# Placing the operands of the matrix products at chosen distances modulo 512 bytes

### What does this kernel compute?

```
shared = new_gelu(xf @ Wfc_s + bfc_s) @ Wproj_s + bproj_s
probs = jax.nn.softmax(xf @ Wr, axis=-1)
topk_p, topk_i = jax.lax.top_k(probs, TOP_K)          # TOP_K = 2
topk_p = topk_p / jnp.sum(topk_p, axis=-1, keepdims=True)
gate = gate.at[jnp.arange(N)[:, None], topk_i].add(topk_p)
for e in range(N_EXPERTS):                             # 8
    h = new_gelu(xf @ Wfc[e] + bfc[e]) @ Wproj[e] + bproj[e]
    routed = routed + h * gate[:, e:e + 1]
...
x = x + jnp.tanh(g_xattn[0]) * xattn(layernorm(x), ctx, mask)
x = x + jnp.tanh(g_ffn[0]) * (shared + routed)(layernorm(x))
```

### What was edited?

`placed` allocates a buffer that begins at a multiple of 512 bytes, with a pad in front of the operand. The turned rows and `ht` get a pad of 0, `fc` 128 bytes, the two slots of `pj` 256 and 480, and `wq` 96. The rows of all these operands are multiples of 512 bytes, so the distance between the two operands of a product is the same modulo 512 for all its pieces. No instruction, wait or order is changed; other buffers move as a consequence.

```diff
+ROW = 512
+FC_OVER, PJ_OVER, WQ_OVER = 128, (256, 480), 96
...
+        def placed(name, k, n, over, stack=ctx):
+            pad = over // 4
+            whole = stack.enter_context(nc.sbuf_tensor(name, [P, pad + k * n], FP32R, align_bytes=ROW))
+            return whole[:, pad:].rearrange("p (k n) -> p k n", k=k)
...
-        y1t_hi = xt_hi = sb("rows_turned_hi", [P, KC, BN], FP32R)
-        y1t_lo = xt_lo = sb("rows_turned_lo", [P, KC, BN], FP32R)
+        y1t_hi = xt_hi = placed("rows_turned_hi", KC, BN, 0)
+        y1t_lo = xt_lo = placed("rows_turned_lo", KC, BN, 0)
...
-        wq_hi = att_sb("wq_hi", [P, KC, D], FP32R)
-        wq_lo = att_sb("wq_lo", [P, KC, D], FP32R)
+        wq_hi = placed("wq_hi", KC, D, WQ_OVER, attention)
+        wq_lo = placed("wq_lo", KC, D, WQ_OVER, attention)
...
-        fc_hi = sb("fc_hi", [P, KC, HID], FP32R)
-        fc_lo = sb("fc_lo", [P, KC, HID], FP32R)
+        fc_hi = placed("fc_hi", KC, HID, FC_OVER)
+        fc_lo = placed("fc_lo", KC, HID, FC_OVER)
...
-        pj_hi, pj_lo = [sb("pj_hi_0", [P, HC, D], FP32R)], [sb("pj_lo_0", [P, HC, D], FP32R)]
+        pj_hi, pj_lo = [placed("pj_hi_0", HC, D, PJ_OVER[0])], [placed("pj_lo_0", HC, D, PJ_OVER[0])]
...
-        ht_hi = sb("ht_hi", [P, HC, BN], FP32R)
-        ht_lo = sb("ht_lo", [P, HC, BN], FP32R)
+        ht_hi = placed("ht_hi", HC, BN, 0)
+        ht_lo = placed("ht_lo", HC, BN, 0)
...
-        pj_hi.append(sb("pj_hi_1", [P, HC, D], FP32R))
-        pj_lo.append(sb("pj_lo_1", [P, HC, D], FP32R))
+        pj_hi.append(placed("pj_hi_1", HC, D, PJ_OVER[1]))
+        pj_lo.append(placed("pj_lo_1", HC, D, PJ_OVER[1]))
```

### What did one profiled run look like?

One profiled execution on the slowest core, in us unless ns is written; L12 is line 12 of the kernel. 1 busy time (PEld: TensorE's weight loads), 2 busy tenths in 40 slices (PEclk: granted clock), 3 DMA queues, 4 the chain that ended last, 5 costly groups with the idle time before them and its releaser, 6 DMA issues.

```text
span 602.9 us, 14085 instructions
## 1 busy us (share of the span) xinstructions
PE 562.7 (93%) x4557; PEld 520.0 (86%) x4557; DVE 486.7 (81%) x1062; ACT 379.0 (63%) x1143; POOL 161.7 (27%) x186
## 2 busy tenths in 40 slices
PE   5889899899998979899999999999999999999993
PEld 4677677677776759899999999999999999999993
DVE  3767767677687688967899989989998998998588
ACT  2668786777787862225577767757766775776230
POOL 2211000000010012002345535544553554452100
PEclk9979999999999998899999999999999999999998
DMA  8670000061001011071577676667657767761462
GB/s 228 193 213 38 19 1 20 14 198 49 0 18 34 4 36 37 18 278 38 179 244 253 188 236 224 213 216 213 245 185 234 235 207 214 219 221 37 138 202 96
DMA packets 68263, 84.95 MB, mean 141 GB/s; under 512 B 10182, under 2 KB 59206, under 8 KB 68102
## 3 DMA queue, kind: packets, MB, share of 16 engines
q1 hardware_dynamic: 63813, 74.30, 38.4%
q0 software_dynamic: 4416, 10.24, 5.8%
HBM read 73.19 MB, written 13.16 MB: 143 GB/s over the span
## 4 chain that ended last, share of the span: by engine, by line
PE 60%; issue 31%; DVE 7%; POOL 1%; ACT 0%; POOLq 0%; ACTq 0%; DVEq 0%
PE scores L837 20%; PE products_pv L851 15%; PE turned L851 14%; PE turned L837 7%; PE turned L823 2%; DVE X L1527 1%; POOL kb L567 1%; PE turned L680 1%; PE misc L898 1%; POOL rstd L559 0%; DVE negmax L1136 0%; DVE pj_lo L1306 0%; PE turned L669 0%; DVE top_i L1380 0%; DVE ht_lo L1327 0%
## 5 line engine op out<-in xcount | busy, mean ns | idle before, releaser
L946 ACT ACTIVATE prob<-scores,negmax 128x154 f32<-128x154 f32 x256 | 96.9, 396 | 41.9 <-DVE negmax L1136 41.6
L1039 ACT ACTIVATE h_f<-scores,b_now 128x256 f32<-128x256 f32 x186 | 78.1, 472 | 59.4 <-PE scores L837 39.7
L837 PE MATMUL scores<-rows_turned_hi,fc_hi 128*128 128x256 f32 x372 | 103.9, 279 | 0.0
L837 PE MATMUL scores<-rows_turned_hi,fc_lo 128*128 128x256 f32 x372 | 103.6, 278 | 0.0
L837 PE MATMUL scores<-rows_turned_lo,fc_hi 128*128 128x256 f32 x372 | 103.5, 278 | 0.0
L976 ACT ACTIVATE pj_hi<-raw_pj 128x512 fp32r<-128x512 f32 x100 | 60.2, 627 | 68.7 <-PE turned L851 68.7
L1327 DVE TENSOR_TENSOR ht_lo<-h_f,ht_hi 128x512 fp32r<-128x512 f32 x124 | 85.5, 690 | 3.4
L1136 DVE TENSOR_REDUCE negmax<-scores 128x3 f32<-128x462 f32 (+1 forms) x96 | 55.2, 581 | 32.1 <-PE scores L700 31.3
L851 PE MATMUL products_pv<-pj_hi,ht_hi 128*128 128x256 f32 x248 | 73.7, 297 | 2.5 <-DVE ht_lo L1327 2.5
L592 POOL DMA_INDIRECT rows<-x_rows,src_row x46 | 51.6, 1123 | 75.3 <-issue 47.1
L851 PE MATMUL products_pv<-pj_lo,ht_hi 128*128 128x256 f32 x248 | 71.0, 286 | 0.0
(11 more groups left out here) (189 smaller groups left out, 1494.9 us busy)
## 6 DMA issues: line engine op xcount, KB each, us to landing
raw_pj<-in_L_ffn_Wproj_dram SPq DMA_DIRECT2D x46, 512.0 KB, 5.0
raw_fc<-in_L_ffn_Wfc_dram SPq DMA_DIRECT2D x23, 1024.0 KB, 4.9
v_blocks<-zeros SPq DMA_DIRECT2D x4, 640.0 KB, 8.0
vs<-v_blocks SPq DMA_DIRECT2D x4, 640.0 KB, 4.6
z_of_choice<-z_rows SPq DMA_DIRECT2D x4, 640.0 KB, 7.6
X<-in_x_dram SPq DMA_DIRECT2D x8, 256.0 KB, 5.4
x_rows<-y SPq DMA_DIRECT2D x8, 256.0 KB, 2.2
raw_fc<-in_L_ffn_Wfc_s_dram SPq DMA_DIRECT2D x2, 1024.0 KB
```

The source lines that it names most:

```text
L837: last = mm(h_bank[p][:, c * BN:(c + 1) * BN], w[:, k, hid], xx[:, k, :], start=k == 0 and i == 0, stop=k == KC - 1 and i == 2)
L946: last = A(prob[:, n, h * KV:(h + 1) * KV], s_bank[u % S_BANKS][:, (h - h0) * KV:(h - h0 + 1) * KV], ACT.Exp, bias=negmax[:, par, j, hf, h ...
L1039: last = A(h_f[:, p, c, :], h_bank[p][:, c * BN:(c + 1) * BN], ACT.Gelu_apprx_tanh, bias=b1_now[:, par, 2 * p + c:2 * p + c + 1])
```

### How long did it take before?

| | |
|---|---|
| median of 3 runs | 606.21 us (605.21 to 606.51) |
| profiled execution, time / span | 604.62 / 602.9 us |
| mean granted TensorE clock | 0.985 |
| busy: PE, PEld, DVE, ACT, POOL | 562.7, 520.0, 486.7, 379.0, 161.7 us |
| first layer (L837): matmuls, three groups into `scores` | 103.9, 103.6, 103.5 us busy, 372 each |
| second layer (L851): matmuls into `products_pv` | 73.7, 71.0, 70.9 us busy, 248 each |
| second layer (L851): matmuls into `turned` | 70.3, 70.3, 70.2 us busy, 248 each |

### Faster or slower?

Change in run time: +1.0%.

The changed kernel took 611.38 us (median of five runs, 610.55 to 614.81) against 605.88 us for the kernel before on the same chip. The ratio, worked out from all runs and not from the two medians, is 1.0103, with a 95% interval from 1.0071 to 1.0134. By the medians the kernel is slower by 5.5 us.

A forecast was written before the change was run, and what follows sets the result against it. The prediction took TensorE to bound the kernel where the routed blocks run; 4.4 ns off each of 2976 matmuls, 13 us in all, was to bring 606 us to 593.0 us, with a range from 577 to 607 us.

The forecast's parts named there:

- TensorE bounds the stretch, and only its pace can change the time: In the routed blocks: TensorE busy for all of both 100 us windows, VectorE 90.03 and 88.92 us; only matmul pace pays.
- The pace depends on which operands are read, so placement matters: In both layers: 3 ns between two equal shapes hints that the excess per matmul depends on the operands read.
- A step of the first layer takes 117 ns, 9 ns over what its columns need: First layer: seven starts lie 0.70 us apart over six steps, 117 ns each, against 108 ns for 256 columns.
- The second layer's 120 ns: Second layer: 32 steps take 3.84 us, 120 ns each, 12 ns of each matmul being something other than columns.
- Somewhat under half of the excess, 4.4 ns a matmul, goes: Over both layers' 2976 matmuls: 4.4 ns less each, 13 us in all, all on the path, hence 593 us.
- the 108 ns worked out from the growth with the columns: Matmul time for 256 columns, from 313 to 378 ns between 308 and 462 columns, 0.42 ns a column.
- The 31 us that the whole excess was to give: Gain if all excess went in both layers: 1488 x (9 + 12) = 31 us, 1.0 us a block.
- The way named for a slower result: First layer falls to the second's 120 ns, costing 1488 x 3 = 4.5 us, giving 611 us; chance of slower 0.13.
- That the weight load's reads and the streaming reads delay each other: Supposed source of the 9 and 12 ns excess per matmul: these reads collide, and placement would change it.

### Why was the prediction wrong?

The main cause of the 5.5 us: the first layer lost a fast pace that it had in 19 of its 31 blocks. There its 48 matmuls went from 5.35 to 5.58 us from first to last start, which is 19 x 0.23 = 4.4 us; in the other 12 blocks they went from 5.53 to 5.58 us, another 0.6 us. Nothing else in these layers moved by as much. In a stretch of 23 routed blocks at a full granted clock (1.00), the same 2251 matmul records took 266.37 us instead of 263.06.

In the runs the fast pace hung on two things, and the change altered both. (Distances are modulo 512 bytes; each ratio is to the kernel before on the same chip.)

- The distance of the stationary operand `fc` from the moving rows. It was 64 bytes and became 128. At 128, in the changed kernel and with the other distances inside the products as before, no first layer ran under 5.57 us. Whether 128 would be slow with the second layer's buffers where they lay before was not tried.
- The place of the second layer's buffers, which are read right ahead, against those of the first. `ht` lay 192 bytes past the turned rows before and 0 after. With `fc` put back to 64 the kernel stayed at 610.47 us (ratio 1.0070, 1.0045 to 1.0095). With all distances inside the products as before, it still took 609.96 us (1.0054, 1.0038 to 1.0070), and first layers right behind a second layer took 5.53 us. Moving the second layer's buffers by 192 bytes from there, so that each lay from `fc` and from the turned rows as before, brought 5.35 us in all routed blocks and 605.06 us (0.9963, 0.9942 to 0.9983).

Point by point:

- **TensorE bounds the stretch, and only its pace can change the time: right.** TensorE has no idle time in the stretch in any kernel, VectorE's busy time there stays at 235.2 to 235.4 us, and the stretch goes from 260.94 to 266.37 us with the pace alone.
- **The pace depends on which operands are read, so placement matters: right.** The same instructions ran at 113, 118, 119 and 120 ns a step at different addresses.
- **A step of the first layer takes 117 ns, 9 ns over what its columns need: this step failed first.** It was read from one block near 400 us, one of the 12 slow ones. In 19 blocks the steps took 113.8 ns. The second layer's 120 ns was read on one `pj` slot too; on the other it took 118 ns. The first layer already had most of what a better placement could give, and a placement chosen by distances alone could take it away.
- **Somewhat under half of the excess, 4.4 ns a matmul, goes: this step set the sign.** No row told which distances are good; that new ones are better than old ones was assumed. The best pace that any run showed was 113 ns, in either layer, and never the 108 ns worked out from the growth with the columns. The 31 us that the whole excess was to give were never there: the best kernel measured was 0.37% faster than the one before on its chip, about 2.2 us.
- **The way named for a slower result, that the first layer falls to the pace of the second and the kernel takes 611 us, is near what came.** The time was 611.38 us. That the figure fits is in part luck: not 1488 matmuls lost 3 ns each, but those of 19 blocks lost 4.9 ns and those of 12 lost 1 ns, which happens to add up to nearly the same.

The Trainium skill, in "TensorE: Matmul & The Clock Gate", section "Step-by-step: what each phase is for", says that TensorE has two independent SBUF read ports and that loading the next weights takes no read bandwidth from the running matmul. By that rule moving buffers would leave the time alone. The runs do not agree with that: 192 bytes on the second layer's buffers, with every distance inside a product kept, moved the stretch from 265.26 to 260.94 us. That the weight load's reads and the streaming reads delay each other, as the prediction supposed, is not shown; the runs show that the pace hangs on where the buffers lie, not where the delay arises.

Open points. The 192 bytes change every distance between the two layers' buffers, and which of them counts was not separated. The distance from `pj` to `fc` is only the one that was argued for: behind slot 0 it is 384 bytes in the changed kernel as before. Nor do distances modulo 512 explain everything. In the kernel before and in the run with the second layer moved, all of them among the operands of the two layers are the same, and yet the 12 first layers behind slot 1 took 5.53 us in the one and 5.35 us in the other. What differs there is where the whole group lies and where the other buffers lie; neither was tried by itself.

### What carries over to other kernels?

Before reading a pace from a trace, read it in several blocks: a matmul stream on fixed addresses can hold more than one steady pace (5.35 and 5.53 us here for the same layer) and keep it for a whole layer. Placement of stationary and moving operands is worth a trial where TensorE has no idle time, but as a measurement of the whole layout: the distance inside one product does not fix the pace. At 64 bytes two paces were open here, and a move of the buffers read just ahead took the stream from one to the other. Here the whole range between the best and the worst layout that was tried was about 1.4% of the time (0.9963 to 1.0103), so it is a last refinement, and one that any later move of a buffer can undo.

### What did the runs show of the hardware that was not expected?

- A stream of FP32R matmuls of 256 columns, each with its own weight load, had steady paces of 113, 118, 119 and 120 ns at a granted clock of 1.00. A stationary operand 64 bytes past the moving one, modulo 512, allowed both 113 and 118 ns, in either layer. At 0 (120 ns), 128 (119 ns), 256 (120 ns) and 32 bytes (118 ns) the routed blocks showed only the one pace.
- A layer kept the pace that it took near its start. With all distances inside the products as before, the first layer ran at 118 ns through all its 47 steps right behind a second layer, and at 113 ns where it came behind the matmuls of the slot table, from the same addresses. With the two `pj` slots exchanged, the one behind the slot table ran at 118 ns.
- In the profiled execution of the changed kernel TensorE waited 0.89 us for VectorE's rows of the slot table, until 263.88 us; from 266 to 274 us the granted clock was 0.50, the lower of its two levels (1.2 and 2.4 GHz), and from 276 to 280 us 1.00 again. The kernel before did not wait there, and its clock was 1.00 from 260 to 280 us. Part of the 9.4 us that TensorE's busy time grew in the two profiled executions is this, and it is not counted in the cause above. The rows of the changed kernel:

```profile
260.00:270.00 10.00, 9.11 (x59) 8.91 (x59) 5.11 (x10) 0.00 (x0) 0.00 (x0) 0.76 1.00 362
270.00:280.00 10.00, 10.00 (x66) 10.00 (x66) 4.30 (x8) 3.85 (x9) 0.00 (x0) 0.73 0.15 59
```
